# Attention kernel on one core: value products of an octet in two visits of four key chunks, behind the second half's transposes of its third and seventh unit

## Chip, core and metric

One core of one Trainium2 chip. The metric is the device time of one execution in microseconds (us); of the kernel before, three executions gave a median of 2426.54 us.

## What is computed

The input x is 4 x 1024 x 512. A conditioning stage and a layer norm with a conditioned scale and shift come first, then attention with 16 heads of 32 channels and an additive bias for every head, then a feed-forward part. The change touches attention alone:

```python
scores = jnp.einsum('bhqd,bhkd->bhqk', q / math.sqrt(HEAD_DIM), k)
scores = scores + attention_bias            # bias: 4 x 16 x 1024 x 1024 f32, 268 MB
scores = jnp.where(src_mask, -jnp.inf, scores.astype(jnp.float32))
probs = jax.nn.softmax(scores, axis=-1)
ctx = jnp.einsum('bhqk,bhkd->bhqd', probs, v)
```

## The kernel before

The stages run one after the other: conditioning, projections, `attention` (L851), `feed_forward` (L1200).

**Tiling of attention.** A *unit* is one head of one batch and 128 queries, so its scores are 128 x 1024. Eight units (r = 0 to 7) are all queries of one head; they are called an *octet*. There are 64 octets and 512 units. A group is four octets (32 units, j = 0 to 31), and the 16 groups are a loop.

**What each engine does for unit j.** Every engine has its own fixed program, in the order in which the code is written, and waits on semaphores:

- TensorE, `scores(j)` (L999): two products of 128x512 into one of two score buffers `p_s[j % 2]` (L1010). For r = 3 two more products add the mask (L1014). It waits until VectorE is done with unit j - 2 (`score_set`).
- VectorE, `biased(j)` (L1137, instruction at L1152): adds the bias to the scores and takes the row's minimum of the negated sum.
- ScalarE, `exponentials(j)` (L1082, L1090): the exponentials, into `prob[j % 4]`.
- TensorE, `transposes(j, half)` (L1017, L1029): four 128x128 transposes for each half of the keys, into one of three PSUM banks `p_t`. The bank is that of three halves ago: `transposes(j, 1)` writes where `transposes(j - 1, 0)` wrote, and waits for `ta_set`, ScalarE's copy out of it; `transposes(j, 0)` waits for VectorE's copy of unit j - 2.
- ScalarE, `half_a(j)` (L1093, L1099), and VectorE, `half_b(j)` (L1155, L1161): copy the two halves to `probt`.
- TensorE, `values` (L1032, L1043): when all eight units of an octet are transposed, one call for each of its eight key chunks (kc = 0 to 7) multiplies by the values. The output is `p_ctx`, 32 partitions for each of four query pairs; each chunk is 4 products (8 instructions in the trace, since each is issued in two passes) that write 32 partitions each.
- At r = 7 the reciprocals of the sums are transposed (L1055), copied by ScalarE (L1112) and multiplied in by VectorE's `normalize` (L1171, L1176).
- GpSimd adds the mask to the bias (L992); SyncE issues the bias loads 16 units ahead, each when `exponentials` of the unit 16 before it is done, and the value loads (`load_values`, L924), which wait until TensorE has used the old ones.

**Order.** ScalarE's queue is `exponentials(j + 2)`, `half_a(j)`; VectorE's is `biased(j + 3)`, `half_b(j)`, and after `half_b` of r = 7 `normalize`. TensorE's queue in one unit is `scores(j + 3)`, `transposes(j, 0)`, the value products if any, `transposes(j, 1)`. The value products of an octet are made while the next octet's units pass: two chunks in each of its units r = 1, 3, 5, 7, set by `VALUES_AT` (L888). A run of value products between other work is called a *visit*.

Of the kernel before, what the change touches and what calls it, by code (L numbers as in the profile page):

```python
# [65 lines left out]
def at_least(eng, sem, value):  # L66

    if isinstance(value, int) and value <= 0:
        return
    eng.wait_ge(sem, value)  # L70
# [780 lines left out]
def attention(nc, io, keep, scratch):  # L851
# [5 lines left out]
    with ExitStack() as ctx:  # L857
# [27 lines left out]
        ctx.callback(k.close)  # L885
        block = ctx.enter_context(nc.Block())

        VALUES_AT = ((), (0, 1), (), (2, 3), (), (4, 5), (), (6, 7))  # L888
        UG = HG * NQT
        T_BANK = [n % 3 for n in range(2 * UG - 1)] + [1]  # L890
        bias_u = io["fside_Bx16xSxS_0"].rearrange("b h (t p) k -> (b h) t p k", p=P)
# [8 lines left out]
        def bank_before(n):  # L900

            return next(i for i in range(n - 1, n - 2 * UG, -1) if T_BANK[i % (2 * UG)] == T_BANK[n])

        def groups(eng, group):
            group(0, True, False)
            with eng.Fori(1, NG - 1) as g:
                group(g, False, False)
            group(NG - 1, False, True)

        def ahead(g, j, last):  # L910

            if j < UG:
                return g, j
            return None if last else (g + 1, j - UG)
# [82 lines left out]
        @block.tensor  # L997
        def _(pe):
            def scores(g, j):  # L999
                h, r = divmod(j, NQT)  # L1000
                at_least(pe, score_set, UG * g + j - 1)
                if r == 0:
                    pe.wait_ge(q_in[h % 2], 16 * (HG // 2 * g + h // 2 + 1))
                    pe.wait_ge(key_in[h % 2], 16 * (HG // 2 * g + h // 2 + 1))
                on_pe = r in PE_MASKS
                if on_pe:
                    pe.wait_ge(mask_in[r], 16 * (g // HG + 1))
                for n in range(S // 512):
                    cols = slice(n * 512, (n + 1) * 512)
                    last = pe.matmul(p_s[j % 2][:, cols], q[:, h % 2, r * P:(r + 1) * P], key[:, h % 2, cols], start=True, stop=not on_pe)  # L1010
                if on_pe:
                    for n in range(S // 512):
                        cols = slice(n * 512, (n + 1) * 512)
                        last = pe.matmul(p_s[j % 2][:, cols], keep["identb"][:, :], mask[:, r, cols], start=False, stop=True)  # L1014
                last.then_inc(qk_ps, 1)

            def transposes(g, j, half):  # L1017
                n = 2 * j + half
                bank, made = p_t[T_BANK[n]], (ta_ps, tb_ps)[half]
                before = bank_before(n)  # L1020
                if half == 0:
                    pe.wait_ge(prob_set, UG * g + j + 1)
                if before % 2 == 0:
                    at_least(pe, ta_set, UG * g + before // 2 + 1)
                else:
                    at_least(pe, tb_set, UG * g + before // 2 + 1)
                for c in range(NKC // 2):
                    kc = half * (NKC // 2) + c
                    last = pe.transpose(bank[:, c * P:(c + 1) * P], prob[:, j % NPROB, kc * P:(kc + 1) * P], keep["ident"][:, :])  # L1029
                last.then_inc(made, 1)  # L1030

            def values(g, h, kc):  # L1032

                octet = HG * g + h
                if kc == 0:
                    pe.wait_ge(ta_set, NQT * (octet + 1))
                    pe.wait_ge(tb_set, NQT * (octet + 1))
                    at_least(pe, ctx_set, octet)
                if h == 0 and kc % 2 == 0:
                    pe.wait_ge(val_in[kc // 2], 16 * (g + 1))  # L1040
                for u in range(NQP):
                    rows = slice(u * HD, (u + 1) * HD)
                    last = pe.matmul(p_ctx[rows, :], val[:, kc, h * HD:(h + 1) * HD], probt[:, h % 2, u, kc, :],  # L1043
                                     start=kc == 0, stop=kc == NKC - 1)
                if kc == NKC - 1:
                    last.then_inc(ctx_ps, 1)
                elif kc % 2:
                    last.then_inc(pv_ps, 1)

            def reciprocals(g, h):  # L1050
                octet = HG * g + h
                pe.wait_ge(spread_set, octet + 1)
                at_least(pe, ctx_set, octet)
                for t in range(2):
                    last = pe.transpose(p_rec[:, t * P:(t + 1) * P], spread[:, t * NQP:(t + 1) * NQP, :].rearrange("p u d -> p (u d)"),  # L1055
                                        keep["ident"][:, :])
                last.then_inc(rec_ps, 1)

            def group(g, first, last):
                for j in range(UG):  # L1060
                    h, r = divmod(j, NQT)
                    then = ahead(g, j + SCORES_AHEAD, last)
                    if then:
                        scores(*then)
                    of = None if first and h == 0 else (g, h - 1) if h else (g - 1, HG - 1)
                    transposes(g, j, 0)
                    for kc in VALUES_AT[r] if of else ():
                        values(*of, kc)
                    transposes(g, j, 1)
                    if of and r == NQT - 1:  # L1070
                        reciprocals(*of)

            for j in range(SCORES_AHEAD):
                scores(0, j)
            groups(pe, group)
            for kc in range(NKC):
                values(NG - 1, HG - 1, kc)
            reciprocals(NG - 1, HG - 1)
# [523 lines left out]
def build_stages(nc, io, out):  # L1602
    scratch = {
        "cond": nc.dram_tensor("cond_scratch", (B, CW), F32).ap(),
        "q": nc.dram_tensor("q_scratch", (B * H, 4, HD, S), F32).ap(),
        "k": nc.dram_tensor("k_scratch", (B * H, 4, HD, S), F32).ap(),
        "v": nc.dram_tensor("v_scratch", (NBLK * KC, P, NT, P), F32).ap(),
        "mask": nc.dram_tensor("mask_scratch", (B * NQT, P, S), BF16).ap(),
        "xo": nc.dram_tensor("xo_scratch", (B * S, D), F32).ap(),
        "ctx": nc.dram_tensor("ctx_scratch", (B * H, P, QP), F32).ap(),  # L1610
        "yb": nc.dram_tensor("yb_scratch", (B * S, D), F32).ap(),
    }
    with ExitStack() as ctx:
        k = Scope(nc, ctx, "k_")
        keep = {"ident": k.sb("ident", [P, P]), "identb": k.sb("identb", [P, P], BF16), "neghalf": k.sb("neghalf", [P, 1]), "eps": k.sb("eps", [P, 1])}
        with ExitStack() as early:
            e = Scope(nc, early, "e_")
            keep["m4"] = e.sb("m4", [P, KC, P])
            keep["rw"] = e.sb("rw", [P, D], F32R)
            keep["wqkv"] = [tuple(e.sb(f"w{n}{part}", [P, KC, D], F32R) for part in ("hi", "lo")) for n in "qkv"]  # L1620
            conditioning(nc, io, keep, scratch)
            projections(nc, io, keep, scratch)
        attention(nc, io, keep, scratch)
        feed_forward(nc, io, keep, scratch, out)
# [23 lines left out]
```

## Time and profile before

| | |
|---|---|
| median of three executions | 2426.54 us (2424.44 to 2430.3) |
| the profiled execution | 2432.66 us, of which 2430.9 us span |
| attention, from the first scores to the last value product | about 510 to 1544 us of the span |
| TensorE busy in the span | 2279.5 us, 94% |
| VectorE, ScalarE, GpSimd busy | 66%, 51%, 48% |

How to read rows: PE is TensorE's matmuls, PEld its weight loads (they overlap PE), DVE is VectorE, ACT ScalarE, POOL GpSimd, SP or SPq SyncE's queue. The profiler models the ends of matmuls, so what matters for TensorE is from start to start.

### The profile page before, as it was taken

Reading aid. Unit: us, or ns where it says so; the run is one execution under the profiler, and the core shown is the slowest. Engines: PE = TensorE matmul, PEld = TensorE weight load, DVE = VectorE, ACT = ScalarE, POOL = GpSimd, SP = SyncE. Lnnn points to the kernel's source line nnn. Section 1 sums busy time; section 2 is a strip of 40 time slices with the busy share of each in tenths; the row PEclk is TensorE's granted clock in tenths of the full one; section 3 lists DMA queues with packets and bytes.
Section 4 is the critical chain, followed back from the end, with each engine's and each line's share of the span. In section 5 each row is a group of like instructions: output and inputs, shape, how many; then the busy total and the mean of one; then the engine's idle time right before and its main releaser. Section 6 shows DMA issues by size and latency. Waiting matters only on the chain. (4 is left out here: it accounts for less than half of the span.)

```text
span 2430.9 us, 45550 instructions
## 1 busy us (share of the span) xinstructions
PE 2279.5 (94%) x14661; PEld 1705.3 (70%) x14725; DVE 1613.2 (66%) x2869; ACT 1251.8 (51%) x2202; POOL 1169.4 (48%) x705
## 2 busy tenths in 40 slices
PE   7599989969999999999999999679999999999999
PEld 1367766747777777777777777467787787877887
DVE  5456655559999999999999999455444444444443
ACT  2133333458888888888888898332111212112121
POOL 4233323179998999899989998010101010010100
PEclk8699999979999999999999999889999999999999
DMA  6278888999999999999999997342211111022110
GB/s 233 92 264 292 302 265 284 331 360 370 346 345 379 339 344 345 382 343 345 344 366 363 345 340 288 88 122 78 64 62 42 57 35 60 26 65 65 43 35 18
DMA packets 242874, 539.06 MB, mean 222 GB/s; under 512 B 29806, under 2 KB 83054, under 8 KB 242811
## 3 DMA queue, kind: packets, MB, share of 16 engines
q1 hardware_dynamic: 232312, 525.35, 60.3%
q10 hardware_dynamic: 10498, 12.94, 1.6%
q8 instruction: 31, 0.51, 0.1%
q14 instruction: 33, 0.26, 0.0%
HBM read 420.73 MB, written 117.47 MB: 221 GB/s over the span
## 5 line engine op out<-in xcount | busy, mean ns | idle before, releaser
L992 POOL TENSOR_TENSOR b_bias<-b_bias,b_mask 128x1024 f32<-128x1024 f32 x448 | 946.6, 2155 | 116.3 <-DMA b_mask<-mask_scratch 74.5
L1152 DVE CUSTOM_DVE_ANT_0 b_bias<-b_p_s,b_bias 128x1024 f32<-128x1024 f32 x512 | 620.0, 1211 | 29.1 <-POOL b_bias L992 18.1
L1090 ACT ACTIVATE b_prob<-b_bias,b_negmax 128x1024 f32<-128x1024 f32 x512 | 588.4, 1149 | 91.4 <-DVE b_negmax L1152 81.2
L1029 PEld LDWEIGHTS b_p_t<-k_ident,b_prob 128*128 128x128 f32 x4096 | 476.1, 141 | 179.9 <-issue 105.0
L1029 PE MATMUL b_p_t<-k_ident,b_prob 128*128 128x128 f32 x4096 | 588.7, 277 | 1.2 <-ACT b_probt L1099 1.1
L1161 DVE COPY b_probt<-b_p_t 128x512 f32<-128x512 f32 x512 | 352.7, 689 | 65.6 <-PE b_p_t L1029 64.4
L1500 ACT ACTIVATE f_act_f<-f_p_h,f_b 128x512 f32<-128x512 f32 x128 | 87.3, 686 | 581.1 <-PE f_p_h L1413 581.1
L1010 PE MATMUL b_p_s<-b_key,b_q 128*128 128x512 f32 x1024 | 366.2, 439 | 21.2 <-DMA b_q<-q_scratch 14.4
L1361 POOL TENSOR_TENSOR f_yb<-f_y,f_b 128x512 f32<-128x512 f32 x32 | 41.3, 1290 | 716.2 <-DVE f_y L1528 707.5
L1099 ACT ACTIVATE b_probt<-b_p_t 128x512 f32<-128x512 f32 x512 | 297.8, 582 | 7.8 <-PE b_p_t L1029 7.7
L1413 PE MATMUL f_p_h<-f_ht_hi,f_w 128*128 128x512 f32 x1024 | 266.9, 403 | 22.7 <-DVE f_act_f L1568 10.5
L1043 PE MATMUL b_p_pair<-b_probt,b_val 128*32 128x256 f32 x4096 | 274.3, 386 | 1.1 <-DVE b_ctxn L1176 1.1
L1413 PEld LDWEIGHTS f_p_h<-f_ht_hi,f_w 128*128 128x128 f32 x1024 | 194.6, 191 | 73.0 <-DVE f_act_f L1568 13.2
L1426 PE MATMUL f_p_o<-f_w,f_act_hi 128*128 128x512 f32 x512 | 202.8, 396 | 0.0
L1428 PE MATMUL f_p_o<-f_w,f_act_lo 128*128 128x512 f32 x512 | 202.8, 396 | 0.0
L1427 PE MATMUL f_p_o<-f_w,f_act_hi 128*128 128x512 f32 x512 | 202.5, 395 | 0.0
L1568 DVE SCALAR_TENSOR_TENSOR f_act_f<-f_p_h,f_b,f_act_f 128x512 f32<-128x512 f32 x128 | 95.8, 749 | 118.1 <-ACT f_act_f L1500 118.1
L1010 PEld LDWEIGHTS b_p_s<-b_key,b_q 128*128 128x128 f32 x1024 | 156.4, 193 | 23.9 <-DMA b_q<-q_scratch 10.4
L1043 PEld LDWEIGHTS b_p_pair<-b_probt,b_val 128*32 128x32 f32 x4096 | 107.7, 109 | 88.1 <-issue 44.2
L1413 PE MATMUL f_p_h<-f_ht_lo,f_w 128*128 128x512 f32 x512 | 142.3, 400 | 0.0
L1528 DVE TENSOR_TENSOR f_y<-f_p_f,f_y 128x512 f32<-128x512 f32 x32 | 22.1, 691 | 178.7 <-PE f_p_f L1386 178.7
L830 DVE TENSOR_TENSOR a_out_lo<-a_out_f,a_out_hi 128x512 fp32r<-128x512 f32 x64 | 57.0, 891 | 101.6 <-ACT a_out_hi L760 101.6
(197 smaller groups left out, 2749.1 us busy)
## 6 DMA issues: line engine op xcount, KB each, us to landing
b_bias<-in_fside_Bx16xSxS SPq DMA_DIRECT2D x512, 512.0 KB, 5.9
b_key<-k_scratch SPq DMA_DIRECT2D x64, 512.0 KB, 6.1
b_q<-q_scratch SPq DMA_DIRECT2D x64, 512.0 KB, 6.9
q_scratch<-a_out_hi SPq DMA_DIRECT2D x64, 256.0 KB, 2.4
q_scratch<-a_out_lo SPq DMA_DIRECT2D x64, 256.0 KB, 2.4
k_scratch<-a_out_hi SPq DMA_DIRECT2D x64, 256.0 KB, 3.9
k_scratch<-a_out_lo SPq DMA_DIRECT2D x64, 256.0 KB, 3.4
c_xin<-in_x SPq DMA_DIRECT2D x4, 2048.0 KB, 13.5
```

What stands on the lines that cost most here:

```text
L992: pool.tensor_tensor(bias[:, buf, :], bias[:, buf, :], mask[:, r, :], ALU.add).then_inc(masked, 1)
L1010: last = pe.matmul(p_s[j % 2][:, cols], q[:, h % 2, r * P:(r + 1) * P], key[:, h % 2, cols], start=True, stop=not on_pe)
L1029: last = pe.transpose(bank[:, c * P:(c + 1) * P], prob[:, j % NPROB, kc * P:(kc + 1) * P], keep["ident"][:, :])
L1043: last = pe.matmul(p_ctx[rows, :], val[:, kc, h * HD:(h + 1) * HD], probt[:, h % 2, u, kc, :], start=kc == 0, stop=kc == NKC - 1)
L1090: act.activation(prob[:, j % NPROB, :], bias[:, j % NBIAS, :], ACT.Exp, bias=negmax[:, h % 2, col:col + 1], scale=-1.0, accum_out=total[:, ...
L1099: act.activation(probt[:, h % 2, r // 2, 0:NKC // 2, t * P:(t + 1) * P], p_t[T_BANK[2 * j]][:, :].rearrange("p (c n) -> p c n", n=P), ACT. ...
L1152: dve.tensor_tensor_reduce(bias[:, j % NBIAS, :], p_s[j % 2][:, :], bias[:, j % NBIAS, :], -1.0, NO_KEY, ALU.add, ALU.min, negmax[:, h % 2 ...
L1161: dve.tensor_copy(probt[:, h % 2, r // 2, NKC // 2:NKC, t * P:(t + 1) * P], p_t[T_BANK[2 * j + 1]][:, :].rearrange("p (c n) -> p c n", n=P ...
L1413: last = pe.matmul(p_h[f % 2][:, :], left, right, start=i == 0, stop=i == len(products) - 1)
L1426: pe.matmul(p_o[t][:, :], hi, w2[0][:, f, :], start=f == 0, stop=False)
L1427: pe.matmul(p_o[t][:, :], hi, w2[1][:, f, :], start=False, stop=False)
L1428: last = pe.matmul(p_o[t][:, :], lo, w2[0][:, f, :], start=False, stop=f == FC - 1)
```

## The change

The table `VALUES_AT` names two units in place of four, with four chunks each, and the value products move from between the two halves of transposes to behind both:

```diff
-        VALUES_AT = ((), (0, 1), (), (2, 3), (), (4, 5), (), (6, 7))
+        VALUES_AT = {2: (0, 1, 2, 3), 6: (4, 5, 6, 7)}
...
                     transposes(g, j, 0)
-                    for kc in VALUES_AT[r] if of else ():
+                    transposes(g, j, 1)
+                    for kc in VALUES_AT.get(r, ()) if of else ():
                         values(*of, kc)
-                    transposes(g, j, 1)
                     if of and r == NQT - 1:
                         reciprocals(*of)
```

No instruction is added or removed, and only TensorE's order changes. In the rows below, which show TensorE's program in the second octet, L1010 are the scores, L1029 the transposes, L1043 the value products (x8 is two chunks), and the place is units r = 1 to 3 of the kernel before:

```order
 L1010 MATMUL b_p_s<-b_key,b_q 128x512 x2
 L1029 MATMUL b_p_t<-k_ident,b_prob 128x128 x4
 L1043 MATMUL b_p_pair<-b_probt,b_val 32x256 x8
 L1029 MATMUL b_p_t<-k_ident,b_prob 128x128 x4
 L1010 MATMUL b_p_s<-b_key,b_q 128x512 x2
 L1029 MATMUL b_p_t<-k_ident,b_prob 128x128 x8
 L1010 MATMUL b_p_s<-b_key,b_q 128x512 x2
 L1029 MATMUL b_p_t<-k_ident,b_prob 128x128 x4
 L1043 MATMUL b_p_pair<-b_probt,b_val 32x256 x8
 L1029 MATMUL b_p_t<-k_ident,b_prob 128x128 x4
```

A visit stands there every second unit, between the fourth and the fifth transpose of it. The same engine and units in the changed kernel:

```order
 L1010 MATMUL b_p_s<-b_key,b_q 128x512 x2
 L1029 MATMUL b_p_t<-k_ident,b_prob 128x128 x8
 L1010 MATMUL b_p_s<-b_key,b_q 128x512 x2
 L1029 MATMUL b_p_t<-k_ident,b_prob 128x128 x8
 L1043 MATMUL b_p_pair<-b_probt,b_val 32x256 x16
 L1010 MATMUL b_p_s<-b_key,b_q 128x512 x2
 L1029 MATMUL b_p_t<-k_ident,b_prob 128x128 x8
```

Unit r = 2 now carries four chunks in one visit, and what follows the visit are the scores of unit j + 4 rather than transposes; units r = 1 and 3 carry none. The second visit stands in the same way in r = 6, and behind r = 7 come the transposes of the reciprocals as before.

## Rows read from the trace of the kernel before

**Rows 1.** The page, its head.

```profile
span 2430.9 us, 45550 instructions
```

**Rows 2.** Busy time by window, the steady part of attention: start:end, length, busy (instructions) of PE, PEld, DVE, ACT, POOL, then clock, DMA share, GB/s.

```profile
550.00:1550.00 1000.00, 987.79 (x9165) 717.54 (x9224) 918.74 (x1608) 886.45 (x1609) 899.66 (x426) 1.00 0.92 339
```

**Rows 3.** Timeline, steady attention: start, length, engine, line, what [idle before].

```profile
1002.24 1.07 PE L1043 MATMUL b_p_pair<-b_probt,b_val 128*32 128x256 f32 x16
...
1003.24 0.66 PE L1029 MATMUL b_p_t<-k_ident,b_prob 128*128 128x128 f32 x4
...
1003.65 0.71 PE L1010 MATMUL b_p_s<-b_key,b_q 128*128 128x512 f32 x2
...
1004.20 1.03 PE L1029 MATMUL b_p_t<-k_ident,b_prob 128*128 128x128 f32 x8
...
1004.54 1.22 DVE L1152 CUSTOM_DVE_ANT_0 b_bias<-b_p_s,b_bias 128x1024 f32<-128x1024 f32 x1
...
1004.99 0.71 PE L1010 MATMUL b_p_s<-b_key,b_q 128*128 128x512 f32 x2
...
1005.10 0.58 ACT L1099 ACTIVATE b_probt<-b_p_t 128x512 f32<-128x512 f32 x1
...
1005.54 0.60 PE L1029 MATMUL b_p_t<-k_ident,b_prob 128*128 128x128 f32 x4
...
1005.68 0.69 DVE L1161 COPY b_probt<-b_p_t 128x512 f32<-128x512 f32 x1
1005.80 1.15 ACT L1090 ACTIVATE b_prob<-b_bias,b_negmax 128x1024 f32<-128x1024 f32 x1
...
1006.07 1.07 PE L1043 MATMUL b_p_pair<-b_probt,b_val 128*32 128x256 f32 x16
1006.28 1.22 DVE L1152 CUSTOM_DVE_ANT_0 b_bias<-b_p_s,b_bias 128x1024 f32<-128x1024 f32 x1
...
1006.95 0.58 ACT L1099 ACTIVATE b_probt<-b_p_t 128x512 f32<-128x512 f32 x1
...
1018.22 1.07 PE L1043 MATMUL b_p_pair<-b_probt,b_val 128*32 128x256 f32 x16
```

**Rows 4.** Waits, 600 to 1500 us: engine, line, waited for: total us, times, longest.

```profile
PEld b_p_t L1029 <- issue: 93.0, 226, 0.4
...
DVE b_probt L1161 <- PE b_p_t L1029: 52.8, 217, 0.3
```

**Rows 5.** Timeline, first octet, which has no visits.

```profile
519.10 0.57 ACT L1099 ACTIVATE b_probt<-b_p_t 128x512 f32<-128x512 f32 x1
...
519.73 0.66 PE L1029 MATMUL b_p_t<-k_ident,b_prob 128*128 128x128 f32 x4 [0.43 <-ACT b_probt L1099]
520.11 1.23 DVE L1152 CUSTOM_DVE_ANT_0 b_bias<-b_p_s,b_bias 128x1024 f32<-128x1024 f32 x1 [1.60 <-POOL b_bias L992]
...
521.40 0.73 PE L1010 MATMUL b_p_s<-b_key,b_q 128*128 128x512 f32 x2 [1.02 <-DVE b_negmax L1152]
...
522.20 1.23 DVE L1152 CUSTOM_DVE_ANT_0 b_bias<-b_p_s,b_bias 128x1024 f32<-128x1024 f32 x1 [0.25 <-PE b_p_s L1010]
```

**Rows 6.** Timeline, DVE at the end of an octet.

```profile
1012.29 0.42 DVE L1176 TENSOR_TENSOR b_ctxn<-b_p_pair,b_recipt 128x256 f32<-128x256 f32 x1
1012.82 1.22 DVE L1152 CUSTOM_DVE_ANT_0 b_bias<-b_p_s,b_bias 128x1024 f32<-128x1024 f32 x1
```

**Rows 7.** Timeline, the last octet's value products, all eight chunks together.

```profile
1538.99 3.66 PE L1043 MATMUL b_p_pair<-b_probt,b_val 128*32 128x256 f32 x64 [1.08 <-DVE b_ctxn L1176]
...
1542.58 0.44 PE L1055 MATMUL b_p_pair<-k_ident,b_spread 128*128 128x128 f32 x2
```

**Rows 8.** Instructions of tile b_ctxn: count, ns min/median/max, first and last start.

```profile
L1176 DVE TENSOR_TENSOR b_ctxn<-b_p_pair,b_recipt x64: 423/425/427, 548.9 to 1543.5; 128x256 f32<-128x256 f32 x64
```

**Rows 9.** Waits of SyncE's queue, 600 to 1500 us.

```profile
SPq L931 <- PE b_p_pair L1043: 82.8, 56, 1.9
```

**Rows 10.** Busy time by window, just behind rows 5 (columns as in rows 2).

```profile
523.50:527.00 3.50, 3.25 (x15) 2.51 (x14) 3.24 (x5) 3.13 (x6) 3.50 (x3) 0.53 1.04 404
```

## Prediction

> **What bounds the kernel now.** I read the views from the whole to the unit. The span is 2430.9 us [rows 1], and attention is 40% of it. By window, TensorE (PE) is busy for 988 of 1000 us of attention at a granted clock of 1.00 (the 2.4 GHz level), with VectorE at 919, GpSimd at 900 and ScalarE at 886 [rows 2]. So PE is first, but the next three are within a tenth of it: whatever PE gives back, they can take only a part of. The waits say the same: no PE row waits for another engine; what stands there is "issue", 93.0 us in 226 places before transposes, while VectorE waits 52.8 us for PE's transposes [rows 4]. The timeline shows where "issue" lies: PE repeats a pattern of two units every 3.83 us (value products at 1002.24 and at 1006.07), and an octet takes 15.98 us (1002.24 to 1018.22) [rows 3]. Four patterns are 15.32 us; the other 0.66 us are the mask products of r = 3 and the transposed reciprocals.
>
> PE's pieces, from start to start [rows 3]: scores 0.55 (1003.65 to 1004.20); eight transposes 0.79 (to 1004.99), four in front of a visit 0.53 (1005.54 to 1006.07); a visit of two chunks 1.00 (1002.24 to 1003.24); four transposes behind it 0.41. A chunk is two rounds of four concurrent products; the last octet's sixteen rounds take 1542.58 - 1538.99 = 3.59 us [rows 7] against 1.00 for four, so one more round costs 2.59/12 = 0.216 us. One transpose in a stream is 0.11 us. A light unit on PE is then 1.34 us, a unit with a visit 2.49 us.
>
> **What the change takes from PE.** A visit has a fixed cost. Four rounds at 0.216 are 0.86 of its 1.00 us, and 0.94 for the eight split transposes against 0.79 unsplit is another 0.15 us: together 0.28 us for going over to the 32-column products and back. Two of four visits disappear, which is 0.57 us an octet. The two that stay go back to scores, not to transposes, a step that no row shows. The nearest is scores from a stop: their record is 0.73 us [rows 5], in the stream 0.71 [rows 3], where it begins while the last transpose still has its 0.11 us slot; so the empty array costs them 0.02 + 0.11 = 0.13 us, where it costs transposes 0.06 (0.41 in front of scores against 0.79 - 4 x 0.11 = 0.35). PE alone would need 15.98 - 0.57 + 2 x (0.13 - 0.06), 15.55 us an octet.
>
> By the Trainium skill (TensorEngine Tiling (Array Packing), Key Properties), changing the tiling mode drains the TensorE, and products with 32 output columns are another mode than 128. The trace agrees: weight loads that otherwise run ahead of the products stop at both edges of a visit, which is the 0.41 us gap in "issue". By that rule alone the change halves the drains, and this is the faster rival below.
>
> **What it does to the order.** The visit is now 1.00 + 4 x 0.216 = 1.86 us in one piece, and stands directly in front of scores(j + 4). VectorE wants new scores every 1.74 us (biased at 1004.54, copy at 1005.68, biased at 1006.28 [rows 3]), that is faster than a visit unit on PE (0.55 + 0.79 + 1.9 = 3.3 us) and slower than a light one (1.34). To bridge it PE has to be ahead when the visit begins. But how far it can be ahead is fixed: transposes(j, 1) need the bank that ScalarE's half_a(j - 1) empties, and that copy stands behind exponentials(j + 1) in ScalarE's queue, which needs biased(j + 1). Before, this bound was not touched, as PE's work was spread evenly. Now it closes a loop, from biased(j) (r = 2 or 6) to biased(j + 4):
>
> - biased(j) to biased(j + 1), with a copy between: 1.74 (1004.54 to 1006.28) [rows 3]
> - biased(j + 1) to exponentials(j + 1): 1.26 (1004.54 to 1005.80)
> - exponentials(j + 1) to half_a(j - 1): 1.15 (1005.80 to 1006.95)
> - half_a(j - 1) to transposes(j, 1) that waited for it: 0.63 (519.10 to 519.73) [rows 5]
> - these four transposes to the visit: 0.53 as in rows 3, and the 0.06 for the start from a stop: 0.59
> - the visit of eight rounds, to the weight load behind it: 1.86
> - scores(j + 4) from a stop, to biased(j + 4): 0.80 (521.40 to 522.20)
>
> The sum is 8.03 us for four units. In one of the two loops of an octet VectorE also runs normalize between the biased steps: between 0.42 (its length) and 0.53 us (to the next start, which there waited for masked scores) [rows 6]; I take 0.47. The octet is 2 x 8.03 + 0.47 = 16.53 us, above PE's own need of 15.55 and above 15.98. The 0.43 us that PE saves become waits, and 0.55 us more are lost.
>
> **What goes with it.** The mask products of r = 3 and the reciprocals, 0.66 us an octet on PE, lie outside the loop, hidden by VectorE's work on the previous scores; if that cover were gone they would add at most 0.66 us. GpSimd's 900 of 1000 us [rows 2] and the loads get more room in a longer octet, so they cost nothing. The value loads wait for the chunks they replace; SyncE waited there already, 82.8 us in 56 places [rows 9]. Chunks 0 and 1 are now used one unit later, about 1.9 us behind the exponentials that release the bias load ahead, and the next bias load stands behind that wait. It is hidden by the lead of the bias loads, 16 units or 32 us. Without this cover it would be up to 1.9 us in each of 15 groups, 28 us.
>
> **The sum.** normalize runs 64 times, from 548.9 to 1543.5 [rows 8], so 63 octets have visits; the last has no scores behind its second one, so I count 62. 62 x 0.55 = 34 us. Against the profiled execution, 2432.7 us, that is 2467; the profiled one was 6 us above the median, and on the median it is 2460 us. The unseen row is the direct step from a visit to scores. Its ends: 0.27 us a visit cheaper, if scores behind a visit went as in the stream (1.00 - 0.86 = 0.14 less of draining, 0.13 less of filling), and some 0.1 dearer, if PE's sequencer, stopped at transposes(j, 1), has its waits for values still ahead. The nearest row is the start from a stop in rows 5, so I take that one. As ScalarE's and VectorE's steps scatter by 0.02 us, 16.53 may well be 16.45. I predict 2459 us.
>
> **Rivals.**
>
> - *Faster: PE stays the bound.* If PE never waited, the time would be its own, 15.55 us an octet: 62 x 0.43 = 27 us less, 2400 us. For it speaks that PE is at 988 of 1000 us [rows 2] and that each visit's fixed cost is real. It decides at the point where the loop falls below half of PE's octet: 7.78 less 0.24 for normalize, 7.54 us, that is 0.5 us less than seven measured steps give. It could do so only if ScalarE's copy did not stand behind the exponentials, and it does. Chance 0.07. This is the skill's rule of the drain by itself.
> - *The same.* If the step from the visit to scores costs as little as in the stream, the loop is 7.76 and the octet 15.99 us, and the time 2427 us. The gain on PE and the loss in the loop cancel. Against it: in every row behind a visit, PE restarts from a drained array. Chance 0.05.
> - *Slower by the clock.* PE will wait some 0.4 us in front of each visit. In the first octet, PE's waits of 0.43 and 1.02 us [rows 5] were followed by 3.5 us at 0.53 of the clock, about the 1.2 GHz level [rows 10]. If a tenth of the time ran at that level, PE's 3.25 us of each loop (0.59 + 1.86 + 0.80) would grow by a tenth: 124 loops x 0.33 = 40 us more, 2500 us. Against it: PE stays busy for 15.5 of 16.5 us, and the steady part showed no drop. Chance 0.03.
> - *Slower, by the loop*: my forecast, chance 0.85.
>
> **Range and chances.** Within the forecast the time goes from 2444 us (half of the unseen step's discount, 16.26 us: 62 x 0.28 = 17) to 2474 us (0.1 us more in each loop, 16.75 us). A difference of 0.2%, 5 us, is about what can be told. Slower by more: 0.88; within: 0.05; faster: 0.07. The range 2442 to 2474 us leaves out the rivals, which hold 0.15, and little of the forecast.
>
> **What the profile after would show.** Octets 16.5 us apart. Value products in runs of x32, 8 us apart, 1.9 us long, followed by scores. VectorE's biased steps (L1152) waiting for PE's scores, near 0.9 us twice an octet, some 110 us in all, where before there was next to none. PE's transposes waiting for ScalarE's copy (L1099), 0.2 to 0.4 us at least twice an octet. "Issue" in front of L1029 gone, and now in front of L1010. ScalarE's half_a waiting for the transposes behind each visit, 0.7 us. The clock at 1.00. If the forecast is wrong, it is most likely because PE shows no waits for L1099 (then the loop isn't closed and the octet is 15.55 us), or because the scores behind a visit start without a gap.

## The result, and the profile after

The changed kernel takes 2462.7 us (median of four, 2457.18 to 2464.72) against 2425.6 us before: ratio 1.0148, interval [1.0135, 1.0161]. It is 37 us slower; the forecast was 2459 us, with 2442 to 2474 as its range. The kernels of an experiment each had the kernel before on the same chip, and its median moved between 2423.8 and 2427.8 us, so ratios and octets say more than single times.

The head of the page and the busy time by window, which answer to [rows 1, 2]:

```profile
span 2459.5 us, 45550 instructions
```

```profile
550.00:1550.00 1000.00, 971.60 (x8884) 715.51 (x8943) 878.44 (x1572) 884.26 (x1572) 894.01 (x423) 1.00 0.92 336
```

TensorE (PE) is busy for 972 us of 1000 where it was 988, and VectorE for 878 instead of 919. The clock is 1.00 and the DMA share 0.92 in both. Nobody does more work; somebody waits. The instructions of tile b_ctxn give the octets, to be held against [rows 8]:

```profile
L1176 DVE TENSOR_TENSOR b_ctxn<-b_p_pair,b_recipt x64: 411/415/425, 542.3 to 1572.9; 128x256 f32<-128x256 f32 x64
```

From the first normalize to the last it is 1030.6 us, before 994.7: 35.9 us more, which is all of the difference within what can be told. (The two profiled spans differ by 28.6 us only: in the profiled execution of before the first scores came 5.8 us later, at 497.4 us (not at about 510, as the table of before has it) against 491.6, and the first normalize 6.6 us later.) Behind the last normalize there are 887 us in both. The waits from 600 to 1500 us, which answer to [rows 4]:

```profile
DVE b_bias L1152 <- PE b_p_s L1010: 108.7, 108, 1.0
ACT b_probt L1099 <- PE b_p_t L1029: 71.6, 108, 0.7
...
PEld b_p_t L1029 <- ACT b_probt L1099: 60.7, 164, 0.5
PEld b_p_s L1010 <- issue: 44.9, 109, 0.4
```

In these 900 us there are 54 octets, so VectorE waits twice an octet, 1.0 us each, for scores; before, it did so nowhere but for the masked ones (L1014, 3.4 us in all). ScalarE's copy waits 0.7 us twice an octet, and PE's transposes wait for that copy three times an octet. "Issue" is gone from the transposes and stands in front of the scores.

One octet of the timeline shows the loop; only its steps stand here, over the loop with normalize and most of the one behind it (answering to [rows 3, 5, 6]):

```profile
1004.09 1.22 DVE L1152 CUSTOM_DVE_ANT_0 b_bias<-b_p_s,b_bias 128x1024 f32<-128x1024 f32 x1 [1.04 <-PE b_p_s L1010]
...
1005.85 0.41 DVE L1176 TENSOR_TENSOR b_ctxn<-b_p_pair,b_recipt 128x256 f32<-128x256 f32 x1
1006.18 1.21 DVE L1152 CUSTOM_DVE_ANT_0 b_bias<-b_p_s,b_bias 128x1024 f32<-128x1024 f32 x1
...
1007.43 1.16 ACT L1090 ACTIVATE b_prob<-b_bias,b_negmax 128x1024 f32<-128x1024 f32 x1 [0.35 <-DVE b_negmax L1152]
...
1008.58 0.58 ACT L1099 ACTIVATE b_probt<-b_p_t 128x512 f32<-128x512 f32 x1
...
1009.21 0.42 PEld L1029 LDWEIGHTS b_p_t<-k_ident,b_prob 128*128 128x128 f32 x4 [0.36 <-ACT b_probt L1099]
...
1009.80 1.93 PE L1043 MATMUL b_p_pair<-b_probt,b_val 128*32 128x256 f32 x32
...
1011.66 0.30 PEld L1010 LDWEIGHTS b_p_s<-b_key,b_q 128*128 128x128 f32 x2 [0.41 <-issue]
...
1012.52 1.22 DVE L1152 CUSTOM_DVE_ANT_0 b_bias<-b_p_s,b_bias 128x1024 f32<-128x1024 f32 x1 [0.97 <-PE b_p_s L1010]
...
1012.86 0.60 ACT L1099 ACTIVATE b_probt<-b_p_t 128x512 f32<-128x512 f32 x1 [0.64 <-PE b_p_t L1029]
...
1014.27 1.22 DVE L1152 CUSTOM_DVE_ANT_0 b_bias<-b_p_s,b_bias 128x1024 f32<-128x1024 f32 x1
...
1015.53 1.15 ACT L1090 ACTIVATE b_prob<-b_bias,b_negmax 128x1024 f32<-128x1024 f32 x1
...
1016.68 0.58 ACT L1099 ACTIVATE b_probt<-b_p_t 128x512 f32<-128x512 f32 x1
...
1017.31 0.42 PEld L1029 LDWEIGHTS b_p_t<-k_ident,b_prob 128*128 128x128 f32 x4 [0.42 <-ACT b_probt L1099]
```

But for the copy at 1012.86, each row starts as soon as the one above it lets it. The loop with normalize takes 1012.52 - 1004.09 = 8.43 us, and the other about 8.10: in it the steps from 1012.52 to the transposes are 4.79 us, and transposes to visit, visit and scores are 0.59, 1.86 and 0.86 as above. Together 16.53 us an octet.

In the second loop there is a second way of the same length, from PE through ScalarE, without VectorE. ScalarE's copy of the unit behind the visit starts at 1012.86, released by PE's transposes, and from there to the copy at 1016.68 its queue has no gap of 0.15 us. The exponentials at 1015.53 begin 0.01 us behind ScalarE's own work before them and 0.04 us behind VectorE's minimum, in the median of 55 such places. So a shorter VectorE step alone would not make this loop shorter.

### The profile page after: what moved, and what is told of

Read it like the earlier page. It is cut to its first block and busy times, and to the rows that moved or that the text cites. A ratio compares the mean times of both kernels' runs of the same rounds, so it can differ in the third digit from the quotient of the medians.

```text
span 2459.5 us, 45550 instructions
## 1 busy us (share of the span) xinstructions
PE 2281.0 (93%) x14661; PEld 1716.4 (70%) x14725; DVE 1591.2 (65%) x2869; ACT 1269.8 (52%) x2202; POOL 1170.5 (48%) x705
## 5 line engine op out<-in xcount | busy, mean ns | idle before, releaser
L1152 DVE CUSTOM_DVE_ANT_0 b_bias<-b_p_s,b_bias 128x1024 f32<-128x1024 f32 x512 | 620.8, 1212 | 149.8 <-PE b_p_s L1010 131.4
L1029 PE MATMUL b_p_t<-k_ident,b_prob 128*128 128x128 f32 x4096 | 574.4, 276 | 27.8 <-ACT b_probt L1099 16.8
L1029 PEld LDWEIGHTS b_p_t<-k_ident,b_prob 128*128 128x128 f32 x4096 | 476.3, 141 | 147.5 <-ACT b_probt L1099 73.5
L1010 PE MATMUL b_p_s<-b_key,b_q 128*128 128x512 f32 x1024 | 368.0, 440 | 21.2 <-DMA b_q<-q_scratch 14.4
L1099 ACT ACTIVATE b_probt<-b_p_t 128x512 f32<-128x512 f32 x512 | 298.2, 583 | 91.5 <-PE b_p_t L1029 91.5
L1043 PE MATMUL b_p_pair<-b_probt,b_val 128*32 128x256 f32 x4096 | 247.3, 382 | 1.1 <-DVE b_ctxn L1176 1.1
L1010 PEld LDWEIGHTS b_p_s<-b_key,b_q 128*128 128x128 f32 x1024 | 155.2, 191 | 75.3 <-issue 56.8
L1043 PEld LDWEIGHTS b_p_pair<-b_probt,b_val 128*32 128x32 f32 x4096 | 120.4, 109 | 88.3 <-issue 22.5
L1575 DVE CAST f_act_hi<-f_act_f 128x512 fp32r<-128x512 f32 x128 | 54.7, 427 | 104.2 <-PE f_p_o L1428 98.7
```

The source lines that it names most:

```text
L1099: act.activation(probt[:, h % 2, r // 2, 0:NKC // 2, t * P:(t + 1) * P], p_t[T_BANK[2 * j]][:, :].rearrange("p (c n) -> p c n", n=P), ACT. ...
L1152: dve.tensor_tensor_reduce(bias[:, j % NBIAS, :], p_s[j % 2][:, :], bias[:, j % NBIAS, :], -1.0, NO_KEY, ALU.add, ALU.min, negmax[:, h % 2 ...
```

## Experiments

The theory ("loop"): the visit stands behind transposes(j, 1), which wait for ScalarE's copy, and in front of scores(j + 4), for which VectorE starves; so the length of a loop over four engine programs sets the pace. The rivals on record were "length" (a visit of 1.86 us starves VectorE wherever it stands), "place" (going from a visit straight to scores is what costs) and that PE itself is the bound of the changed kernel.

**The two halves of the change apart.** First the table alone, with the visits left between the halves (against the kernel before):

```diff
-        VALUES_AT = ((), (0, 1), (), (2, 3), (), (4, 5), (), (6, 7))
+        VALUES_AT = {2: (0, 1, 2, 3), 6: (4, 5, 6, 7)}
...
                     transposes(g, j, 0)
-                    for kc in VALUES_AT[r] if of else ():
+                    for kc in VALUES_AT.get(r, ()) if of else ():
                         values(*of, kc)
                     transposes(g, j, 1)
```

> The change's table alone (units 2 and 6, four chunks each), with the visits left between the two halves of transposes. Loop theory (the loss comes from the visit standing behind transposes(j, 1), which wait for ScalarE's copy of unit j - 1): the visit now stands in front of that wait, the loop is open, and an octet falls to about 15.74 us, 0.24 below before: some 15 us faster than before, 2411 us. Rival, length (a visit of 1.86 us starves VectorE wherever it stands): as slow as the change, about 2460 us. Rival, place (what costs is that scores come straight behind a visit): this kernel keeps transposes there, so it gains what it saves on TensorE, up to 35 us, 2391 us.

Measured: 2408.5 us, ratio to before 0.9946 [0.9929, 0.9963], by which it is 13 us faster. Waits from 600 to 1500 us, and the octets:

```profile
DVE b_probt L1161 <- PE b_p_t L1029: 70.4, 114, 0.7
PEld b_p_t L1029 <- issue: 41.6, 101, 0.4
...
PEld b_p_t L1029 <- ACT b_probt L1099: 24.6, 70, 0.4
```

```profile
L1176 DVE TENSOR_TENSOR b_ctxn<-b_p_pair,b_recipt x64: 414/415/425, 537.2 to 1520.1; 128x256 f32<-128x256 f32 x64
```

There is no wait of L1152 for L1010 among them: VectorE's new wait is for the second half's transposes, which stand behind the visit, and there it has slack. The visits are as long as in the change, so "length" falls. "Place" at its size on record, 2391 us, was not reached either. The gap in "issue" is now in 101 places where [rows 4] had 226.

What PE gives back can be read here too, from the starts of its scores:

```profile
1004.49 0.71 PE L1010 MATMUL b_p_s<-b_key,b_q 128*128 128x512 f32 x2
...
1005.57 1.93 PE L1043 MATMUL b_p_pair<-b_probt,b_val 128*32 128x256 f32 x32
...
1007.84 0.71 PE L1010 MATMUL b_p_s<-b_key,b_q 128*128 128x512 f32 x2
```

A unit with four chunks takes 3.35 us from scores to scores. With a light one of 1.34 that is 0.29 us less than the two units of 2.49 that it replaces, 0.58 an octet. But less than half of it arrives: most octets take 15.72 us where before they took 15.98, as expected. The rest went into PE's waits for ScalarE's copy, 24.6 us in 900.

Then the place alone, with the old table (against the changed kernel; the lines below the dots are unchanged):

```diff
-        VALUES_AT = {2: (0, 1, 2, 3), 6: (4, 5, 6, 7)}
+        VALUES_AT = {1: (0, 1), 3: (2, 3), 5: (4, 5), 7: (6, 7)}
...
                     transposes(g, j, 0)
                     transposes(g, j, 1)
                     for kc in VALUES_AT.get(r, ()) if of else ():
                         values(*of, kc)
```

> The change's place alone: two chunks in units 1, 3, 5 and 7 as before, but behind both halves of transposes. Loop theory: with 1.00 us visits the loop has room and TensorE is the bound again; its pieces are only a little dearer (scores from a drained array 0.13 us, transposes no longer split, 0.06 less), so an octet takes about 16.05 us: 4 us slower than before, 2430 us. Rival, length: the same, no loss, 2426 us. Rival, place (going from a visit to scores is what costs): four such steps an octet instead of two, so at least the change's loss, 2460 us or more.

Measured: 2437.8 us, ratio 1.0063 [1.005, 1.0076], 14 us slower, where the loop theory had 4. "Length" (2426 us) falls by the interval, and "place" at the size on record (2460 us or more) falls with it, with four steps from a visit to scores an octet. About half of the 16 us by which the normalize steps lie further apart (1010.4 us against 994.7) is a wait that I had not worked out. In most octets the normalize steps are 16.0 to 16.25 us apart, in the last of each group of four 16.58. That octet's unit 7, in PE's timeline:

```profile
696.72 0.60 PE L1029 MATMUL b_p_t<-k_ident,b_prob 128*128 128x128 f32 x4
697.57 0.65 PE L1029 MATMUL b_p_t<-k_ident,b_prob 128*128 128x128 f32 x4 [0.25 <-DVE b_probt L1161]
698.15 1.07 PE L1043 MATMUL b_p_pair<-b_probt,b_val 128*32 128x256 f32 x16
```

A group's last half does not follow the rotation of three: the list `T_BANK` (L890) ends in bank 1, which half 61 used, not in bank 0. So the last transposes wait for VectorE's copy of the unit just before, 0.85 us from half to half instead of 0.44, and here the visit stands behind that wait. From scores to scores this unit takes 3.18 us where the other octets' takes 2.71, so it is 0.47 us in one octet of four. In the other octets the same count gives 16.11 us, 0.13 more than before, and the starts on PE show where:

```profile
1000.80 0.71 PE L1010 MATMUL b_p_s<-b_key,b_q 128*128 128x512 f32 x2
1001.35 1.04 PE L1029 MATMUL b_p_t<-k_ident,b_prob 128*128 128x128 f32 x8
1002.31 1.07 PE L1043 MATMUL b_p_pair<-b_probt,b_val 128*32 128x256 f32 x16
1003.32 0.73 PE L1010 MATMUL b_p_s<-b_key,b_q 128*128 128x512 f32 x2
1003.88 1.03 PE L1029 MATMUL b_p_t<-k_ident,b_prob 128*128 128x128 f32 x8
```

Eight transposes in front of a visit take 0.96 us instead of 0.53 and 0.41 in two parts, and scores behind a visit hold up the transposes behind them for 0.02 us more than the 0.55 in the stream (0.56 to 0.57), not for 0.13. The expectation counted wrongly as well: four steps at its own 0.13 - 0.06 us are 0.28 us an octet, not 0.07, and would have made 2444 us. That it came as near as it did is in part luck.

The two halves of the change are worth -13 and +14 us; together they cost 37. They do not add, as a loop would have it. The table alone leaves PE waits of some 0.3 us an octet for ScalarE's copy, but not enough to reach the old 15.98; the place alone leaves PE busy all the time. Only together do they close a loop that is longer than before's octet.

**Opening the loop without touching PE's program.** The changed kernel, with one constant of ScalarE's order altered:

```diff
-EXP_AHEAD = 2
+EXP_AHEAD = 1
```

> The changed kernel, only ScalarE's order altered: the exponentials run one unit ahead instead of two, so that the copy of unit j - 1 stands behind exponentials(j) and no longer behind exponentials(j + 1). TensorE's and VectorE's programs are untouched. Loop theory: the arc from biased to the copy is 1.74 us shorter, other paths bind, and an octet takes about 15.9 us: 38 us faster than the change, about 2422 us. Rivals, length and place, both facts of TensorE's program: unchanged at 2460 us, or slower, since ScalarE has less lead.

Measured: 2423.4 us, ratio to before 0.9997 [0.9987, 1.0007], so the 37 us of loss are gone. Most octets take 15.91 us, as expected. Timeline of ScalarE and a visit:

```profile
1000.06 1.15 ACT L1090 ACTIVATE b_prob<-b_bias,b_negmax 128x1024 f32<-128x1024 f32 x1
...
1000.81 1.93 PE L1043 MATMUL b_p_pair<-b_probt,b_val 128*32 128x256 f32 x32
...
1001.19 0.59 ACT L1099 ACTIVATE b_probt<-b_p_t 128x512 f32<-128x512 f32 x1
1001.67 1.15 ACT L1090 ACTIVATE b_prob<-b_bias,b_negmax 128x1024 f32<-128x1024 f32 x1
...
1002.67 0.30 PEld L1010 LDWEIGHTS b_p_s<-b_key,b_q 128*128 128x128 f32 x2 [0.41 <-issue]
...
1003.54 1.23 DVE L1152 CUSTOM_DVE_ANT_0 b_bias<-b_p_s,b_bias 128x1024 f32<-128x1024 f32 x1 [0.77 <-PE b_p_s L1010]
```

Visits, the 0.41 us gap behind them and the steps to scores are the same as in the change, and VectorE still waits for the scores behind one, here 0.77 us. But transposes no longer wait for L1099 at all among the waits of 600 to 1500 us; they wait for exponentials (45.9 us). So an edit on another engine takes back the whole loss. "Length" and "place", both facts of TensorE's program, can't explain that; a loop through ScalarE's queue does.

This run also has PE's program of the change in places where it waits for nothing. There a unit with a visit takes 3.38 us from scores to scores (1007.38 to 1010.76) and the light one behind it 1.36. With the two such visits, 1.36, three light units of 1.34, and 1.58 and 1.79 us for those with the reciprocals and the mask products, PE's own need in the change is 15.51 us an octet.

**Is PE the bound?** Four more transposes an octet, in a unit outside the loops, in the changed kernel; the same edit in the kernel before as a control (the extra transposes write again what is there already):

```diff
+                twice = 2 if half == 0 and j % NQT == 4 else 1
-                for c in range(NKC // 2):
+                for c in [*range(NKC // 2)] * twice:
```

> The changed kernel with four more transposes on TensorE, the first half of unit 4 of each octet made twice into the same bank (0.44 us an octet, 64 times). Loop theory: unit 4 is outside the loops and TensorE waits there anyway, so the time stays within 3 us of the change, about 2462 us. Rival (TensorE itself is the bound of the changed kernel, and its 16.5 us are drains and work): 64 x 0.44 = 28 us more, about 2490 us.

> Control to the run with more transposes: the same four extra transposes (first half of unit 4 of each octet, made twice), here in the kernel before. Both theories agree that TensorE is the bound before, so all of it should show: 64 x 0.44 = 28 us, about 2452 us. If it cost nothing here too, the other run would say nothing.

Measured: 2461.5 us in the change (2462.7 without; ratio to before 1.0146 against 1.0148), and 2453.8 us in the kernel before, ratio 1.0116 [1.0096, 1.0135], 26 us. The same 0.44 us an octet costs nothing in the one and nearly all of itself, 26 of 28 us, in the other. The normalize rows, first the change's, then before's:

```profile
L1177 DVE TENSOR_TENSOR b_ctxn<-b_p_pair,b_recipt x64: 412/414/424, 544.8 to 1575.4; 128x256 f32<-128x256 f32 x64
```

```profile
L1177 DVE TENSOR_TENSOR b_ctxn<-b_p_pair,b_recipt x64: 423/425/426, 542.2 to 1564.2; 128x256 f32<-128x256 f32 x64
```

From first to last it is 1030.6 us with the extra work and 1030.6 without; in the kernel before 1022.0 against 994.7. So in the changed kernel PE's own work does not set the pace.

**Other places, and faster versions.** Long visits ahead of both halves, in units 2 and 5 (against the kernel before):

```diff
-        VALUES_AT = ((), (0, 1), (), (2, 3), (), (4, 5), (), (6, 7))
+        VALUES_AT = {2: (0, 1, 2, 3), 5: (4, 5, 6, 7)}
...
+                    for kc in VALUES_AT.get(r, ()) if of else ():
+                        values(*of, kc)
                     transposes(g, j, 0)
-                    for kc in VALUES_AT[r] if of else ():
-                        values(*of, kc)
                     transposes(g, j, 1)
```

> Long visits of four chunks ahead of both halves of transposes, straight behind the scores, in units 2 and 5; everything else as in the change. Loop theory: the scores VectorE needs next are made just before the visit, and the wait for ScalarE's copy comes behind it, so the loop is open; an octet of about 15.66 us: 20 us faster than before, 2404 us. Rival, length: as slow as the change, 2460 us.

Measured: 2411.7 us, ratio 0.994 [0.9923, 0.9956]: 15 us faster against 20 expected. Most octets take 15.61 us, but the normalize steps at the passage from one group to the next are 16.0 to 16.1 apart. "Length" falls here as well.

A visit between the halves in unit 2 and one ahead of the transposes in unit 6, with less lead (against the changed kernel):

```diff
-EXP_AHEAD = 2
+EXP_AHEAD = 1
...
+                    for kc in VALUES_AT[r] if of and r == 6 else ():
+                        values(*of, kc)
                     transposes(g, j, 0)
+                    for kc in VALUES_AT[r] if of and r == 2 else ():
+                        values(*of, kc)
                     transposes(g, j, 1)
-                    for kc in VALUES_AT.get(r, ()) if of else ():
-                        values(*of, kc)
```

> A version meant to beat both: a visit between the halves in unit 2 and one ahead of the transposes in unit 6, exponentials one unit ahead. By the loops' lengths an octet is about 15.56 us, where TensorE is the bound again: 26 us faster than before, 2398 us. Rival: ScalarE with one unit of lead stalls somewhere the timeline of before doesn't show, and it is no faster than the long visits between the halves, 2408 us.

Measured: 2405.5 us, ratio 0.9913 [0.9895, 0.993], 22 us faster against 26 expected (relative to the before of the same chip, 2427.8). Three of four octets take 15.56 us, the expected length, and the one at the passage between groups 15.8.

Visits between the halves in units 3 and 7, and ScalarE's copy ahead of the exponentials (against the kernel before):

```diff
-        VALUES_AT = ((), (0, 1), (), (2, 3), (), (4, 5), (), (6, 7))
+        VALUES_AT = {3: (0, 1, 2, 3), 7: (4, 5, 6, 7)}
...
                     transposes(g, j, 0)
-                    for kc in VALUES_AT[r] if of else ():
+                    for kc in VALUES_AT.get(r, ()) if of else ():
                         values(*of, kc)
                     transposes(g, j, 1)
...
+                    half_a(g, j)
                     if then:
                         exponentials(*then)
-                    half_a(g, j)
```

> The same aim by another way: long visits between the halves in units 3 and 7, and ScalarE makes half_a(j) before exponentials(j + 2), so the copy that empties the bank never stands behind exponentials. By the loops' lengths about 15.59 us an octet: 24 us faster than before, 2400 us. Rival: exponentials(j + 2) now wait for the transposes of unit j, and the lead that they lose costs as much as the loop gave: 2424 us or more.

Measured: 2399.3 us, ratio 0.9887 [0.9868, 0.9906], 28 us faster than before: the fastest kernel here, and the rival (2424 us or more) falls. Its window and its normalize steps:

```profile
550.00:1500.00 950.00, 950.00 (x9030) 711.12 (x9029) 896.11 (x1587) 843.58 (x1586) 892.43 (x423) 1.00 0.94 353
```

```profile
L1176 DVE TENSOR_TENSOR b_ctxn<-b_p_pair,b_recipt x64: 423/425/426, 541.0 to 1511.9; 128x256 f32<-128x256 f32 x64
```

PE's records cover the whole window, and an octet takes 15.58 us in the mean (15.59 expected). That is near the prediction's 15.55 by coincidence only: 15.55 holds two steps from a visit to scores, and here transposes follow. By the same terms PE's own need in this order is 15.98 - 0.57 = 15.41 us. The rest are short waits of PE, some of them for exponentials (33.9 us before weight loads in 900), and a longer octet at the passage between groups.

**The two edits of that version in other company.** The change with ScalarE's copy first, PE's program as in the change:

```diff
+                    half_a(g, j)
                     if then:
                         exponentials(*then)
-                    half_a(g, j)
```

> The change with ScalarE's order alone altered in another way than by less lead: half_a(j) stands ahead of exponentials(j + 2), and these stay two units ahead. Loop theory: the arc from biased to the copy no longer holds an exponential of 1.15 us, but the exponentials now wait for the late transposes behind a visit; some 16.2 us an octet: 20 us faster than the change, 2440 us. Rivals, length and place: 2462 us.

And the visits between the halves in units 3 and 7, with ScalarE's old order (against the kernel before):

```diff
-        VALUES_AT = ((), (0, 1), (), (2, 3), (), (4, 5), (), (6, 7))
+        VALUES_AT = {3: (0, 1, 2, 3), 7: (4, 5, 6, 7)}
...
                     transposes(g, j, 0)
-                    for kc in VALUES_AT[r] if of else ():
+                    for kc in VALUES_AT.get(r, ()) if of else ():
                         values(*of, kc)
                     transposes(g, j, 1)
```

> Long visits between the halves in units 3 and 7, ScalarE's order as in the change: the other edit of the fastest version alone. By the loops' lengths 15.9 us an octet, 5 us faster than before, 2420 us; so the fastest version owes most of its gain to the copy that goes first. Rival: the units 3 and 7 themselves make the gain, 2400 us.

Measured: for the first 2453.4 us, ratio 1.0135 [1.0105, 1.0165], 9 us faster than the change by the medians where 20 were expected (8 us from the first normalize to the last); for the second 2431.9 us, ratio 1.0034 [1.002, 1.0048], 7 us slower than before where 5 us faster were expected. So the visits in units 3 and 7 are a small loss with ScalarE's old order, and the copy that goes first turns them into the largest gain. The copy alone, in the kernel before, was not run. What it would do there is not shown, only that in the change it gives 8 or 9 us. The waits of the first of the two show where its gain went:

```profile
ACT b_probt L1099 <- PE b_p_t L1029: 139.8, 109, 1.7
DVE b_bias L1152 <- PE b_p_s L1010: 60.1, 109, 0.8
```

VectorE waits less for scores (60.1 us against 108.7 in the change), but ScalarE's copy now waits for late transposes with the exponentials queued behind it, 139.8 us against 71.6. I had named this wait and priced it too low: its octets are 16.30 us apart, and 16.4 and 16.8 in two of four, against the 16.2 expected. Which of the steps at the passage between groups makes the 16.8 stays open. The second kernel's octets take 16.0 us where 15.9 were expected. In them PE's transposes wait 0.3 to 0.5 us for ScalarE's copy twice an octet (38.1 us in 112 places), a wait that its expectation does not name.

## Why the prediction was right

**Where the bound lies.** Right: PE was the bound before (0.44 us more on it cost 26 us), and the next engines stood close behind.

**What PE gives back.** Right in size, and the term of going over to scores by luck. Two visits fewer were to give 0.57 us an octet, and the version with visits between the halves shows 0.58. PE's own need in the change was put at 15.55 us, and it is 15.51. But in it the step to scores was put at 0.13 us and costs PE 0.02, while the eight transposes in front of a visit were put at 0.88 us (0.79 and 0.09 for the start of a visit) and take 0.96 to 0.97. The two misses nearly cancel. Neither is a term of the forecast's time, which the loop sets. No version turned all of the 0.57 us into time.

**The loop.** Right in the wait that closes it and in every arc, though the second way through ScalarE, as long as VectorE's in one of the two loops, was not seen. Step by step, forecast and then measured in the timeline after: biased to biased 1.74 and 1.75; to exponentials 1.26 and 1.25 to 1.26; to the copy 1.15 and 1.15; to the transposes 0.63 and 0.63; to the visit 0.59 and 0.59; the visit 1.86 and 1.86; a visit's scores to biased 0.80 and 0.86 (1011.66 to 1012.52); normalize 0.47 and 0.34 (2.09 us from 1004.09 to 1006.18, less 1.75). Two sizes were off and cancel: 2 x 0.06 against 0.13 us, so that the octet came out at the forecast's 16.53. For scores behind a visit I had taken the row of a start from a stop in the first octet; the real step is 0.06 us longer, and why the score products end that much later was not tested. Normalize lets the next biased step in before it ends (0.33 us from start to start), so that its own length was not the lower bound I had taken it for.

**What rests on the clock, the loads, the masks.** Right: the clock stayed at 1.00, and no engine in the loop waited for a load. The mask products and reciprocals added nothing: the two loops, which don't hold them, make up the 16.53 us by themselves. GpSimd's waits for bias loads grew from 40.3 to 68.1 us in 900 and reached nobody.

**The sum.** 62 x 0.55 = 34 us forecast, 35.9 measured from normalize to normalize. Of the rest about 1 us is that the octet at the passage between groups takes 16.6 us rather than 16.53, which was not traced. Another 0.4 us is the last octet with visits, which lost 0.97 us (14.77 to 15.74) instead of 0.55.

**The rivals.** The faster one, the drain rule of the Trainium skill (TensorEngine Tiling (Array Packing), Key Properties) by itself, is not what happened. That fewer visits free time on PE is shown (0.29 us for each visit less), and where the visits were halved otherwise, 13 to 28 us came out. These orders differ from the change's, so they don't measure this rival's 27 us. That the freed time is the drain itself is argued and not shown. The trace agrees with the rule as far as a gap of 0.41 us stands behind each visit, but a gap of the same kind, 0.27 us, stands in front of the mask products (L1014), whose weights are 128x128 like those before them. "The same" fell with the scores behind a visit, which reached VectorE 0.86 us after their weight load; it had wanted 0.27 us less in the loop. The clock stayed at 1.00 in the steady part.

**The profile after.** As named: octets of 16.5 us, runs of x32, L1152 waiting twice an octet, L1099 waiting 0.7 us, "issue" moved from L1029 to L1010. PE's waits for L1099, forecast at two or more an octet, were three.

## What to carry to other kernels

When an engine that is 99% busy gets cheaper work in bigger pieces, look up what it has to be ahead by when a big piece begins, and which wait stops it from being ahead. Follow that wait through the other engines' queues back to the piece: if the sum of starts around this loop is longer than the engine's own work per turn, the sum is the time, and here rows of the trace before gave it to 0.1 us for each loop. Try the big piece in front of the wait for a buffer, not behind it (13 us faster than before in the same units, but 7 us slower one unit later, so the place in the octet counts too), and the copy that empties the buffer ahead of long work in its queue (together with the visits one unit later, 28 us faster).

## What the runs showed that was not expected

- The last half of a group takes a bank out of turn, and with a visit behind it this costs 0.47 us once in four octets. Where the unit carries a visit between its halves, as in the kernel before, the wait was covered (2.70 us from scores to scores, as in the other octets).
- Scores directly behind a visit reach VectorE 0.86 us after their weight load, where the same behind a wait in the first octet took 0.80 [rows 5].
